# Segmented scatter kernel: ranking decoupled from the scatters by a ring of positions, smaller last segments folded after the ranking

### What is the reference?

```python
row = edge_index[0]                       # src, 400000 indices below 12500
seg_sum = jax.ops.segment_sum(edge_attr, row, num_segments=N)
seg_max = jax.ops.segment_max(edge_attr, row, num_segments=N)
cnt = jax.ops.segment_sum(jnp.ones((edge_attr.shape[0], 1), edge_attr.dtype), row, num_segments=N)
seg_mean = seg_sum / jnp.maximum(cnt, 1.0)
seg_max = jnp.where(cnt > 0, seg_max, 0.0)
h = jnp.concatenate([seg_sum, seg_max, seg_mean, u[batch]], axis=1)
h = jax.nn.relu(h @ W1 + b1)
...
x = x + (h @ W2 + b2)
```

### What was edited?

- The segments are (chunks, planes, parts a round): (4, 8, 1), (13, 14, 1), (66, 39, 3), (27, 22, 2), (11, 13, 1), (4, 8, 1). The last was (10, 12, 1).
- VectorE writes positions into `ahead`, a ring of 16 chunks; only chunk 0 is written to `position` directly. SyncE copies each group from the ring into `position` by a DMA once the group's slot has been scattered, behind the edge load and the fill of that group.
- Segments 0 to 2 are folded during the ranking of chunks 7 to 13, 20 to 26 and 95 to 115. Segments 3 and 4 are folded after the ranking has ended, in loops of their own.
- The loads of the planes are issued by ScalarE, which waits for the segment's scatters, and no longer by SyncE.
- In the closing stage VectorE computes the mean and the masked maximum with one instruction each, in place of seven small ones each on ScalarE, and TensorE's order puts `sum_last(f + 1)` before `sum_out(f)`.

```diff
-SEGMENTS = [(4, 8, 1), (13, 14, 1), (57, 36, 3), (24, 18, 2), (17, 15, 1), (10, 12, 1)]
+SEGMENTS = [(4, 8, 1), (13, 14, 1), (66, 39, 3), (27, 22, 2), (11, 13, 1), (4, 8, 1)]
+FOLD_AT = [7, 20, 95]
...
-    LEAD = 3
-    SP_LEAD = 1
+    RING = 16
     LAG_OUT = 2
     LAG_STORE = 5
-    EARLY, MIDDLE, REMAIN = 3 * FILLS, 8 * FILLS, 6 * FILLS
+    EARLY_END, MIDDLE_END, LATE_END = 4, 12, 18
+    EARLY, MIDDLE, REMAIN = [(z - a) * FILLS for a, z in ((1, EARLY_END), (EARLY_END, MIDDLE_END), (MIDDLE_END, LATE_END))]
...
+        ahead = sb("ahead", [P, RING, CHUNK], I32)
...
-        left_t = sb("left_t", [P, BLOCKS], FP32)
+        left_t = sb("left_t", [P, SEGS, BLOCKS], FP32)
...
+        def lands(q, at):
+
+            return q * (16 + 32 * (CHUNKS - 1)) + (at * 32 + 16)
+
+        def sent(q, s):
+
+            return q * (CHUNKS * 16 * GROUP) + first[s + 1] * 16 * GROUP
...
-        def run_chunks(eng, q, lead, chunk):
-
-
-            for s in range(SEGS):
-                a, z = first[s], first[s + 1]
-                ahead = lead if s > 0 else 1
-                for c in range(a, a + ahead):
-                    chunk(q * CHUNKS + c, c, c * GROUPS, s, None)
-                a += ahead
-                if s > 0:
-                    k = parts[s - 1]
-                    with eng.Fori(0, ROUNDS) as r:
-                        for j in range(k):
-                            chunk(q * CHUNKS + (r * k + (a + j)), r * k + (a + j), None, s, pair_at(s - 1, q, r, j))
-                    a += ROUNDS * k
-                if z > a:
+        def run_chunks(eng, q, chunk, begin_fold=None):
+
+
+            spans = [(FOLD_AT[k], FOLD_AT[k] + ROUNDS * parts[k]) for k in range(FOLDED_EARLY)]
+            cuts = sorted(c for c in {0, 1, 2, RING, RING + 1, CHUNKS} | set(first) | {c + 1 for c in first[0:SEGS]}
+                          | {c for span in spans for c in span} if not any(a < c < z for a, z in spans))
+            for a, z in zip(cuts, cuts[1:]):
+                s = next(k for k in range(SEGS) if a < first[k + 1])
+                if a in FOLD_AT:
+                    of = FOLD_AT.index(a)
+                    k = parts[of]
+                    assert z - a == ROUNDS * k
+                    if begin_fold is not None:
+                        begin_fold(of)
+                    opening = [(c - a) // k for c in first if a < c < z]
+                    edge = sorted({0, ROUNDS} | set(opening) | {r + 1 for r in opening})
+                    for ra, rz in zip(edge, edge[1:]):
+                        s = next(i for i in range(SEGS) if a + ra * k < first[i + 1])
+                        if ra in opening:
+                            for j in range(k):
+                                at = ra * k + (a + j)
+                                s = next(i for i in range(SEGS) if at < first[i + 1])
+                                chunk(q * CHUNKS + at, at, at * GROUPS if at in first else None, s,
+                                      pair_at(of, q, ra, j), a > RING)
+                        else:
+                            with eng.Fori(ra, rz) as r:
+                                for j in range(k):
+                                    chunk(q * CHUNKS + (r * k + (a + j)), r * k + (a + j), None, s,
+                                          pair_at(of, q, r, j), a > RING)
+                elif z == a + 1:
+                    chunk(q * CHUNKS + a, a, a * GROUPS if a in first or a < 2 else None, s, None, a > RING)
+                else:
                     with eng.Fori(a, z) as c:
-                        chunk(q * CHUNKS + c, c, None, s, None)
+                        chunk(q * CHUNKS + c, c, None, s, None, a > RING)
+
+        def load_half(eng, s, f, r, h):
+            plane = BASE[s] + r
+            part = rows[plane * PLANE:(plane + depth[s]) * PLANE, :]
+            eng.dma_start(win[:, h, 0:depth[s], :],
+                          part.rearrange("(w p b) f -> p w (b f)", p=P, b=BLOCKS)[:, :, bass.ds(f * COLS, COLS)])\
+                .then_inc(win_loaded[h], 16)
+
+        def run_folds(eng, q, fold, begin_fold=None):
+
+
+            for of in range(FOLDED_EARLY, LAST):
+                if begin_fold is not None:
+                    begin_fold(of)
+                with eng.Fori(0, ROUNDS) as r:
+                    for j in range(parts[of]):
+                        fold(pair_at(of, q, r, j))
...
-                def chunk(c, at, n, s, pair):
-                    done = early_filled if s == 0 else \
-                        middle_filled if s == 1 and (n is not None or pair is not None) else \
-                        late_filled if s == 1 or (s == 2 and (n is not None and n < (FILL_CHUNKS + 1) * GROUPS)) else None
-                    if n == 0:
-                        done = None
+                def chunk(at, done):
+                    c = q * CHUNKS + at
                     for k in range(GROUPS):
-                        if n != 0:
-                            sp.wait_ge(edges_sent[k], c * (16 * GROUP))
+                        sp.wait_ge(edges_sent[k], c * (16 * GROUP))
                         load_group(c, at, k)
                         if done is not None:
                             fill(at * FILLS + (BASE[1] - FILLS + k), done)
                             if k == GROUPS - 1:
                                 fill(at * FILLS + (BASE[1] - 1), done)
-                        if pair is not None and k in (2, 4):
-                            of, p, f, r, _ = pair
-                            h = k // 2 - 1
-                            sp.wait_ge(win_raised, p * 2 + (h + 1))
-                            sp.wait_ge(unit_summed, p * 2 + (h + 1))
-                            load_half(of, f + h, r, h)
-                    if n == first[3] * GROUPS:
-                        load_x()
+                        sp.wait_ge(position_ready, c * GROUPS + (k + 1))
+                        sp.dma_start(position[:, k * GROUP:(k + 1) * GROUP],
+                                     ahead[:, at % RING, k * GROUP:(k + 1) * GROUP]).then_inc(edges_loaded[k], 16)
 
                 for r in range(ranks[0]):
                     fill(BASE[0] + r, first_filled)
-                run_chunks(sp, q, SP_LEAD, chunk)
+                for k in range(GROUPS):
+                    load_group(q * CHUNKS, 0, k)
+                for a, z, done in ((1, EARLY_END, early_filled), (EARLY_END, MIDDLE_END, middle_filled),
+                                   (MIDDLE_END, LATE_END, late_filled), (LATE_END, first[3], None),
+                                   (first[3], CHUNKS, None)):
+                    if a == first[3]:
+                        load_x()
+                    with sp.Fori(a, z) as at:
+                        chunk(at, done)
...
-                            pool.wait_ge(edges_loaded[k], c * 16 + 16)
+                            pool.wait_ge(edges_loaded[k], lands(q, at))
...
-                def chunk(c, at, n, s, pair):
+                def chunk(c, at, n, s, pair, wrapped):
                     for g in range(GROUPS):
                         step(c, at, None if n is None else n + g, g, s)
-                        if pair is not None and g < 4:
+                        if pair is not None and g > 0:
                             half = depth[pair[0]] // 2
-                            sum_ranks(pair, g // 2, *((0, half), (half, depth[pair[0]]))[g % 2])
-
-                run_chunks(pe, q, LEAD, chunk)
+                            sum_ranks(pair, (g - 1) // 2, *((half, depth[pair[0]]), (0, half))[g % 2])
+
+                def fold(pair):
+                    for h in range(2):
+                        sum_ranks(pair, h, 0, depth[pair[0]])
+
+                run_chunks(pe, q, chunk)
                 for g in range(LAG_PLACE):
                     step(q * CHUNKS + CHUNKS, CHUNKS, G_ALL + g, g, LAST)
                 pe.wait_ge(count_copied, q * SEGS + SEGS)
                 turn_counts(LAST)
                 pe.wait_ge(left_step, q * (3 * SEGS) + 3 * SEGS)
                 nc.tensor.transpose(most_ps, most_p[:, :], ident_f[:, :]).then_inc(most_turned, 1)
+                run_folds(pe, q, fold)
...
-                for f in range(HALVES + 1):
-                    if f < HALVES:
-                        sum_last(f)
-                    if f > 0:
-                        transpose_cat(f - 1)
-                        sum_hidden(f - 1)
-                        sum_out(f - 1)
+                sum_last(0)
+                for f in range(HALVES):
+                    transpose_cat(f)
+                    sum_hidden(f)
+                    if f + 1 < HALVES:
+                        sum_last(f + 1)
+                    sum_out(f)
...
+                def begin_fold(s):
+                    for k in range(GROUPS):
+                        act.wait_ge(edges_sent[k], sent(q, s))
+
+                def load_pair(pair, h):
+                    of, p, f, r, _ = pair
+                    act.wait_ge(win_raised, p * 2 + (h + 1))
```

(155 more changed lines are left out.)

11 lines of the change are left out of this document (5 added, 6 removed).

### What does the profiler show before the change?

One profiled execution on the slowest core, in us unless ns is written; L12 is line 12 of the kernel. 1 busy time (PEld: TensorE's weight loads), 2 busy tenths in 40 slices (PEclk: granted clock), 3 DMA queues, 4 the chain that ended last, 5 costly groups with the idle time before them and its releaser, 6 DMA issues.

```text
span 4170.3 us, 86514 instructions
## 1 busy us (share of the span) xinstructions
PE 2928.4 (70%) x19988; PEld 2198.6 (53%) x19988; DVE 2473.2 (59%) x10126; ACT 1833.8 (44%) x5913; POOL 3033.5 (73%) x3143
## 2 busy tenths in 40 slices
PE   5677668876666666666666667887786777767857
PEld 3455446654444444444444456666665565546645
DVE  5466438863333343333333368888884777748877
ACT  4444444454444444444444444444444444444335
POOL 5777777777777777777777777777777777777740
PEclk8578658875555555555555588888886888859878
DMA  7899974411111111111111143333322333224434
GB/s 296 331 382 379 348 279 119 119 26 26 26 26 26 26 26 26 26 26 26 26 26 26 41 123 106 115 109 115 110 80 66 86 95 86 74 61 124 125 93 135
DMA packets 410044, 454.49 MB, mean 109 GB/s; under 512 B 65002, under 2 KB 381460, under 8 KB 409620
## 3 DMA queue, kind: packets, MB, share of 16 engines
q1 hardware_dynamic: 309876, 401.37, 29.2%
q0 software_dynamic: 100000, 51.40, 5.1%
HBM read 221.50 MB, written 231.02 MB: 109 GB/s over the span
## 4 chain that ended last, share of the span: by engine, by line
POOL 48%; issue 22%; DVE 12%; PE 9%; DMA 7%; POOLq 1%; ACT 1%; DVEq 1%; SPq 0%; ACTq 0%
POOL sorted_rows L443 48%; DVE peak_ps L819 4%; DMA sorted_rows<-edges,position 4%; DMA edges<-in_edge_attr 3%; PE misc_ps L535 2%; PE start_ps L504 2%; DVE raised L802 2%; DVE picked L748 1%; PE place_ps L508 1%; DVE raised L831 1%; PE same_ps L477 1%; DVE hot_owner L739 1%; PE place_ps L510 1%; ACT start_sb L627 1%; PE same_ps L480 1%
## 5 line engine op out<-in xcount | busy, mean ns | idle before, releaser
L443 POOL DMA_INDIRECT sorted_rows<-edges,position x3125 | 3024.7, 968 | 984.1 <-issue 934.9
L508 PE MATMUL place_ps<-start_sb,lent 98*128 98x128 bf16 x3125 | 856.4, 274 | 976.2 <-DVE rank_f L748 975.4
L627 ACT ACTIVATE start_sb<-start_ps 98x128 bf16<-98x128 f32 x3125 | 867.5, 278 | 1199.3 <-PE place_ps L510 577.6
L748 DVE CUSTOM_DVE_ANT_0 picked<-place_ps,hot_owner 128x128 bf16<-128x128 f32 x3125 | 864.2, 290 | 405.3 <-PE place_ps L510 350.9
L504 PE MATMUL start_ps<-hot_owner,hot_block 128*98 128x128 bf16 x3125 | 942.6, 302 | 178.8 <-ACT start_sb L627 134.8
L508 PEld LDWEIGHTS place_ps<-start_sb,lent 98*128 98x128 bf16 x3125 | 389.8, 125 | 1072.3 <-DVE rank_f L748 1054.9
L510 PE MATMUL place_ps<-hot_owner,lent 128*128 128x128 bf16 x3125 | 870.4, 279 | 0.0
L504 PEld LDWEIGHTS start_ps<-hot_owner,hot_block 128*98 128x98 bf16 x3125 | 468.9, 150 | 758.3 <-ACT start_sb L627 640.5
L760 DVE SCALAR_TENSOR_TENSOR position<-rank_c,src_f 128x5 int32<-128x5 f32 x625 | 103.9, 166 | 1182.8 <-DMA sorted_rows<-edges,position 1143.2
L480 PE MATMUL same_ps<-lent 98*128 98x128 bf16 x3125 | 702.2, 283 | 0.0
L648 ACT ACTIVATE lent<-hot_t_ps 98x256 bf16<-98x256 bf16 x625 | 239.7, 384 | 1025.1 <-PE hot_t_ps L464 1017.8
(11 more groups left out here) (84 smaller groups left out, 1729.9 us busy)
## 6 DMA issues: line engine op xcount, KB each, us to landing
sorted_rows<-zeros SPq DMA_DIRECT2D x110, 1568.0 KB, 17.4
win<-sorted_rows SPq DMA_DIRECT2D x56, 1344.0 KB
edges<-in_edge_attr SPq DMA_DIRECT2D x625, 80.0 KB
sorted_rows<-edges,position POOLq DMA_INDIRECT x3125
win<-sorted_rows SPq DMA_DIRECT2D x28, 1008.0 KB
win<-sorted_rows SPq DMA_DIRECT2D x14, 1680.0 KB
win<-sorted_rows SPq DMA_DIRECT2D x14, 1568.0 KB
win<-sorted_rows SPq DMA_DIRECT2D x14, 896.0 KB
```

The costliest lines, as they stand in the source:

```text
L443: nc.gpsimd.indirect_dma_start(out=rows[:, :], out_offset=bass.IndirectOffsetOnAxis(ap=position[:, t:t + 1], axis=0), in_=edges[:, k, j * ...
L508: nc.tensor.matmul(place_slot(j), hot_block_t[:, slot, j * P:(j + 1) * P], start_sb[:, j, :], start=True, stop=False)
L627: nc.scalar.activation(start_sb[:, j, :], start_ps[0:BLOCKS, 0:P], ACT.Copy)\
L748: nc.vector.tensor_tensor_reduce(out=picked[:, j, :], in0=place_slot(j), in1=hot_owner[:, t, :], scale=1.0, scalar=0.0, op0=ALU.mult, op1= ...
```

### How fast was the old version?

| what | value |
|---|---|
| time, median of 3 | 4174.26 us (4174.24 to 4174.28) |
| profiled execution, its own time | 4172.13 us |
| its span | 4170.3 us |
| POOL (GpSimd) busy | 3033.5 us, 73% of the span |
| PE (TensorE) busy | 2928.4 us, 70% |
| DVE (VectorE) busy | 2473.2 us, 59% |
| ACT (ScalarE) busy | 1833.8 us, 44% |
| mean granted TensorE clock | 0.693 |

### What was predicted before the run?

GpSimd's scatters were taken to bound the kernel from 41.1 to 4017.4 us; -17 - 2 (closing stage) + 5 (stalls) + 5 (late fold) = -9 from 4174, and 4164 us was predicted, between 4143 and 4190.

### What happened to the run time?

| kernel | time, median | lowest to highest | last scatter ends | start of the bias add | from there to the end |
|---|---|---|---|---|---|
| before | 4174.24 us (5 runs) | 4172.87 to 4174.28 | 4018.4 us | 4019.5 us | 150.8 us |
| after | 4154.44 us (5 runs) | 4151.86 to 4158.02 | 4030.2 us | 4031.9 us | 122.3 us |

What follows compares the result with a forecast made beforehand.

Steps and rivals of the forecast that it cites:

- The scatters bound the kernel, so the run-ahead itself gains little: Scatter stage: ranking ahead removes a wait VectorE had and GpSimd did not; gain a few microseconds at most.
- Copies behind the fills cost 5 us of stalls: Scatters between 300 and 400 us, DMA engines full: position copies queue behind fills, 5 us of new stalls.
- Segment 4's fold ends 5 us late: After the ranking: segment 4, folded during the last four chunks' scatters, ends about 5 us after the last scatter.
- A closing half takes 7.6 us, bound by the chain through sums, transposes and copies: Closing stage: halves fall from 8.8 to about 7.6 us, the chain binding; 14 x 1.2 = 17 us less.
- 2 us at the end: End of the closing stage: 2 us less, beside the 17 us from its fourteen halves.

### Why was the prediction right, and where its terms were off?

The measured time, 4154.4 us against 4174.2, is 0.47% faster (0.36 to 0.58%), as forecast in direction and inside the range. The forecast gain was 10 us, the measured one 20.

**Main cause.** The closing stage behind the last scatter shrank from 150.8 to 122.3 us. With the ranks of the last segment cut from 12 to 8 and the network of the closing stage left as it was, it took 126.8 us: 24.0 of the 28.5 us are the smaller segment. With the new network alone (mean and maximum on VectorE, TensorE's order changed), at 12 ranks, it took 160.2 us and the kernel 4183.2 us, 9 us slower than before. VectorE sets the pace at 12 ranks, so work put on it is paid for. At 8 ranks the new network gave 4.5 us, and it gave them at the end of the stage. Behind the last pair sum the old network needed 31.3 us and the new one 24.0, while from the first pair sum to the last the new one was 2.8 us slower. Part of the tail is TensorE's clock, 0.62 of full speed with the old network and 1.00 with the new, which makes 2.8 us in the last matmuls (6.45 against 3.68 us). The 4.5 us rest on one profile with the old network; four profiles with the new one and 8 ranks gave 121.8 to 122.4 us.

**"The scatters bound the kernel, so the run-ahead itself gains little."** Right. GpSimd's gaps are the same 0.30 us in both kernels. VectorE's wait for scatters before it may write a position fell from 1143.2 to 580.6 us and no scatter came sooner: each of the 3125 started at least 0.3 us later than before. What the run-ahead buys is elsewhere: the ranking ends in time for segments 3 and 4 to be folded beside scatters. Held to one chunk of lead with everything else kept, the kernel took 4488.7 us (one run), for those folds then ran behind the last scatter, and for the larger pairs of segment 2 held up scatters by 35.7 us.

**"Copies behind the fills cost 5 us of stalls."** Wrong in its cause. From 300 to 400 us, with the DMA engines full, 79 scatters ran before and 79 after, and no gap over 0.4 us exists anywhere between scatters of the changed kernel. The scatter stage still ended 11.9 us later, a term that was missing. The scatters themselves got longer: 196 took over 1.0 us before, 328 after, with 31.7 and 43.7 us over the usual 0.956, a difference of 12.0 us. It came back in two more kernels: with the scatter stage as before and only the closing network new, the sum was 32.8 us; with the scatter stage of the changed kernel and the old closing network it was 42.5 us. Before, from 1041 to 1541 us (POOL busy, scatters, clock, DMA share, GB/s):

```profile
1041.00:1541.00 500.00, 379.56 (x396) 0.52 0.11 26
```

After, in the same stretch, with the ranking running freely (six scatters fewer in 500 us):

```profile
1041.00:1541.00 500.00, 381.36 (x390) 0.86 0.12 26
```

A timeline of the changed kernel shows how one is stretched. `hot_owner` has both inputs in SBUF and runs to 1103.85; the scatter that starts at 1103.63 takes 1.04 us:

```profile
1102.37 0.96 POOL L481 DMA_INDIRECT sorted_rows<-edges,position  x1 [0.30 <-issue]
...
1103.36 0.49 DVE L792 TENSOR_TENSOR hot_owner<-owner,iota_b 128x640 bf16<-128x640 bf16 x1
...
1103.63 1.04 POOL L481 DMA_INDIRECT sorted_rows<-edges,position  x1 [0.30 <-issue]
```

`hot_owner` is the second of two VectorE instructions that build each group's one-hot tables; the first, `hot_block`, has both inputs in SBUF too and starts 0.7 to 1.0 us ahead. From before to after, the stretch by `hot_block` grew from 10.3 to 19.6 us, that by `hot_owner` from 18.2 to 19.5, and that by the first maximum of a fold, again with both inputs in SBUF, from 2.3 to 4.3. All but one of the 328 stretched scatters began while such an instruction ran. An added VectorE instruction with both inputs in SBUF stretched 172 of the 179 scatters that began while it had 0.16 us or more to go; the same instruction with one input in PSUM stretched none of 176. The Trainium skill, SBUF — State Buffer, Who interferes with whom, says: "A DVE instruction with two SBUF inputs contends with a GpSimd instruction that reads SBUF". These two runs agree.

How many scatters are met is a matter of alignment. Before, VectorE waited on a scatter in 393 of the 625 groups, after in 198, and such a wait puts its next instructions at a steady place against the scatters. With the ring and its copies kept and that wait put back the stretched time was 35.2 us, `hot_block`'s part of it 11.5 us; in the changed kernel they were 43.7 and 19.6. So the copies are not the cause. That the steady place is the reason for the difference is argued from this one run, not shown by itself. The instruction with a PSUM input, harmless itself, raised the sum to 61.2 us, with `hot_block`'s part at 35.3 us: it shifted the others.

**"Segment 4's fold ends 5 us late."** The terms of that sum, 119 us of pairs and 9 us of first load against 127 us of scatters, give 1 us, and 5 were put down. Measured were 1.7 us: the pairs cost 17.0 us each, as forecast, the first instruction came 8.6 us after the segment's last scatter had ended, and the fold ended at 4031.9 us. The kernel before started its closing stage 1.2 us after the last scatter, so the fold cost 0.5 us. It is not always so little: with the old closing network, and with the added instruction that reads PSUM, three window loads of this fold came 1.4 to 2.7 us late each and it ended 7.3 and 7.4 us after the last scatter. What makes them late stays open. The first two instructions of that fold, behind a wait of 92 us that VectorE could afford:

```profile
3912.26 0.21 DVE L851 TENSOR_TENSOR peak_ps<-left_t,iota_f 128x42 f32<-128x42 f32 x1 [92.12 <-DMA win<-sorted_rows]
3912.51 1.56 DVE L856 SCALAR_TENSOR_TENSOR raised<-peak_ps,win 128x1344 f32<-128x1344 f32 x1
```

**"A closing half takes 7.6 us, bound by the chain through sums, transposes and copies."** This step failed. Halves take 6.83 us from the third on, and VectorE is never idle in them, so it is VectorE that binds. The forecast's own VectorE work, 8.8 less 2.5 plus 0.8, was 7.1 us and near the mark; the chain was sized too long. Even with the old network, where TensorE's output does make VectorE wait at eight ranks, halves took 7.0 us. From the first pair sum to the last the stage became 22.1 us shorter (113.6 to 91.5) where 17 were forecast, and it would have been 25 without one wait of 3.1 us in its second half, where TensorE ran at a granted clock of 0.53. In the new order TensorE runs the next half's sums while ScalarE works on this half's hidden layer; what the order gives by itself was not tested.

**"2 us at the end."** Too small: the tail behind the last pair sum shrank by 6.3 us (30.3 to 24.0). 2.5 us of it are VectorE's shorter last half. The other 3.8 lie in the network behind it: ScalarE's small instructions are gone from the path, and the output's matmuls took 1.75 us in place of 3.09, at a granted clock of 1.00 in place of 0.60. The forecast had no term for the clock.

**Sum.** Forecast: -17 - 2 + 5 + 5 = -9. Spans: -28.5 (closing: 22.1 between pair sums, 6.3 in the tail) + 11.9 (scatters) + 0.5 (fold) = -16.1; the medians say -19.8, and the changed kernel's runs lie between 4151.9 and 4158.0 us. That the forecast came as close as 10 us is partly luck: 9 us too little gain in the closing stage stood against a missing 12 us of longer scatters and 10 us of stalls and late fold that hardly came.

### What carries over to other kernels?

Cut the work that stands behind the last unit of the bottleneck engine, and judge a move between engines at the size it will have after the cut: the same new network cost 9 us at 12 ranks and gave 4.5 us at 8. Giving an engine off the path more freedom brought no scatter forward here and cost 12 us in longer ones, so compare the bottleneck's instruction lengths, not only its waits. Where GpSimd issues indirect DMAs all the time, look at which VectorE instructions have both inputs in SBUF; the three kinds with one input in PSUM that were counted stretched none of the 842 scatters they met.

### What did the runs show of the hardware?

- An indirect DMA of 128 rows that begins while VectorE runs an instruction with two SBUF inputs takes longer by the time that this instruction still has to run, less about 0.125 us: `hot_owner` ended 0.22 us into one scatter, which took 0.08 us longer, and the added instruction ended 0.36 us into another, which took 0.23 us longer. Over the 307 scatters that `hot_block` and `hot_owner` stretched in the changed kernel, what is taken off lies between 0.12 and 0.13 us in nine of ten.
- The instruction has to be running already when the scatter begins. In the changed kernel 559 `hot_block` and `hot_owner` began inside a scatter that no such instruction had met at its start, 126 of them within its first 0.11 us, and none of these scatters was stretched.
- VectorE is hardly held in return: `hot_owner` took 0.479 to 0.560 us over 625 times with a median of 0.486.
- Gaps between scatters stayed at 0.30 us whatever ran beside them, as long as the position was there: the longest is 0.32 us in six of the seven profiles. In the seventh, with the ranking held to one chunk of lead, 15 are longer, up to 6.9 us.
